# Split contexts kept in DRAM, direct moves of head outputs, swapped norm buffers and more weight splitting on ScalarE in a two-block cross-attention kernel

### What does this kernel compute?

```python
# block 0
x = x + cross_attention(layer_norm(x), ctx, wq1, wk1, wv1, wo1, bias_k1, bias_v1)   # 16 heads of 128
x = x + cross_attention(layer_norm(x), ctx, wq2, wk2, wv2, wo2, bias_k2, bias_v2)
x = x + gelu(layer_norm(x) @ w_fc1 + b_fc1, approximate=False) @ w_fc2 + b_fc2
# block 1
q, k, v = heads(layer_norm(x) @ q_w + q_b), heads(ctx @ k_w + k_b), heads(ctx @ v_w + v_b)  # 16 heads of 32
attn = softmax(where(mask, q @ k.T / sqrt(32), finfo.min))
hidden = (attn @ v) @ cproj_w + cproj_b + x
out = hidden + gelu(layer_norm(hidden) @ fc_w + fc_b, approximate=True) @ proj_w + proj_b
```

### Which lines change?

- The first block writes each of the 8 contexts, once split, to DRAM (`c_parts`), 16 stores. Block 1 loads the two parts from there, and GpSimd's `split_context` is gone.
- SyncE moves `heads_out` into `attnT` directly, in four transfers a step at the end of its iteration, and `y_parts` is gone. ScalarE waits for these four before it writes the next `heads_out`.
- Norm 8 and norm 9 trade buffers; the second half's outputs go to `hT0`, so that their moves wait for the queries (`q1_mm`) instead of for the first half's projection (`c_mm`).
- The high parts of the MLPs' `a` tiles are made by ScalarE, as those of the `b` tiles are.
- At the start: `x` comes in two transfers, the four first key products stand ahead of the first query product, ScalarE loads two function tables ahead of their use, and the first norm is passed on chunk by chunk.
- Tiles for block 1's projection and second MLP come one by one.

```diff
-    for h in range(HG):
-        add(-1, "k", 0, h)
-        add(-1, "q", 0, h)
+    for kind, h in (("k", 0), ("k", 1), ("q", 0), ("k", 2), ("k", 3), ("q", 1), ("q", 2), ("q", 3)):
+        add(-1, kind, 0, h)
...
-        add(T_ATT1 + 14, "1c", 0, j)
-        add(T_ATT1 + 30, "1c", 1, j)
+        add(T_ATT1 + 12 + j, "1c", 0, j)
+        add(T_ATT1 + 29 + j // 2, "1c", 1, j)
...
-    return key[0] == "b" and key[1] % NF > 0
+    return key[0] == "b" and key[1] % NF > 0 or key[0] == "a" and key[1] % NF > 2
...
+SAVED = [4, 5, 6, 7, 20, 21, 22, 23]
...
-        attnT, heads_out = qT, qs[1]
+        attnT, heads_out = [qT, hT0], qs[1]
...
-            return 1 if li in (5, 9) else 0
+            return 1 if li in (5, 8) else 0
...
-8: (S.q1_mm, 8), 9: (S.c_mm, 2 * DC)
+8: (S.c_mm, DC), 9: (S.c_mm, 2 * DC)
...
+            def save_ctxT(i, p_):
+                sp.wait_ge(S.cT_lo, 2 * i + 2)
+                batch = stage_of(i // NB)[0] * NB + i % NB
+                sp.dma_start(c_dram[batch, :, p_], f32(ctxT[:, i % 2, p_, :])).then_inc(S.ctx_saved, 16)
...
             def load_ctxT(i):
...
+                if i >= 4 * GN:
+                    sp.wait_ge(S.ctx_saved, 32 * BATCH)
+                    for p_ in range(2):
+                        sp.dma_start(f32(ctxT[:, i % 2, p_, :]), c_dram[i - 4 * GN, :, p_])\
+                            .then_inc(S.ctxT_in[i % 2], 16)
+                    return
...
-            def save_heads(t):
-                sp.wait_ge(S.y_lo, t + 1)
-                sp.dma_start(y_dram[t], f32(heads_out[:])).then_inc(S.y_out, 16)
-            def load_heads(t):
-                b, j = divmod(t, 4)
-                sp.wait_ge(S.y_out, 16 * (t + 1))
-                if b >= NB:
-                    sp.wait_ge(S.c_mm, DC)
...
             def move_heads(t):
                 b, j = divmod(t, 4)
                 sp.wait_ge(S.y_lo, t + 1)
+                if b >= NB:
+                    sp.wait_ge(S.q1_mm, 8)
                 for i in range(HG):
                     r, a = slice(i * HD1, (i + 1) * HD1), j * ROWS + b % NB * LQ
-                    sp.dma_start(f32(attnT[r, :, a:a + LQ]), f32(heads_out[r, :, i * LQ:(i + 1) * LQ]))\
+                    sp.dma_start(f32(attnT[b // NB][r, :, a:a + LQ]), f32(heads_out[r, :, i * LQ:(i + 1) * LQ]))\
                         .then_inc(S.at_in, 16)
...
             for s in range(NS + BEHIND):
                 if s + 1 < NS:
                     load_k(s + 1)
-                if s >= BEHIND + 1:
-                    save_heads(s - BEHIND - 1)
...
-                if s >= BEHIND + 1:
-                    load_heads(s - BEHIND - 1)
                 load_jobs(jobs_due(T_ATT1 + s - 1) + STAGE)
-            move_heads(NS - 1)
+                if s >= BEHIND:
+                    move_heads(s - BEHIND)
...
-            extra += [(T_ATT1 + 4 * (b - 2) + 2.2, 2, second_context, b) for b in range(2, BATCH)]
...
-            keys(0)
-            keys(1)
+            for n in range(4):
+                keys(n)
             queries(0, 0)
...
             def value_sum1_high(s):
                 act.wait_ge(S.a_mm, s + 1)
                 if s:
-                    act.wait_ge(S.y_out, 16 * s)
+                    act.wait_ge(S.at_in, 64 * s)
...
             act.wait_ge(S.eps_ready, 1)
+            nc.scalar.activation(stat[:, 13:14], eps, ACT.Square).then_inc(S.table_a, 1)
+            context_high(0)
             norm_square(0)
-            context_high(0)
+            nc.scalar.activation(stat[:, 14:15], eps, ACT.Sqrt).then_inc(S.table_a, 1)
             norm_std(0)
...
                 for F in range(NF):
+                    if F + 3 < NF:
+                        tile_high(("a", NF * m + F + 3))
                     if F + 2 < NF:
                         gelu_high(NF * m + F + 2)
...
                     if F + 1 < NF:
-                        second_high(NF * m + F + 1)
+                        tile_high(("b", NF * m + F + 1))
```

More of the change, by code:

```diff
@@ L154, in job_list @@
         add(T_MLP[0] + NF - 2 + j // 2, "1q", j)
-        add(T_ATT1 + 14, "1c", 0, j)
-        add(T_ATT1 + 30, "1c", 1, j)
+        add(T_ATT1 + 12 + j, "1c", 0, j)
+        add(T_ATT1 + 29 + j // 2, "1c", 1, j)
     F = NF
-    for t in (("a", F), ("a", F + 1), ("b", F), ("a", F + 2)):
-        add(T_ATT1 + 20, *t)
+    for k, t in enumerate((("a", F), ("a", F + 1), ("b", F), ("a", F + 2))):
+        add(T_ATT1 + 20 + k, *t)
     for f in range(1, NF):
@@ L174, in by_scalar @@
 def by_scalar(key):
-    return key[0] == "b" and key[1] % NF > 0
+    return key[0] == "b" and key[1] % NF > 0 or key[0] == "a" and key[1] % NF > 2
 POOL_HIGH = list(itertools.accumulate(not by_scalar(key) for _, key in JOBS))
+SCALAR_HIGH = list(itertools.accumulate(by_scalar(key) for _, key in JOBS))
 def jobs_due(step):
@@ L226, in build @@
     k_dram = nc.dram_tensor("k_parts", [NS, P, 2, LT], F32, kind="Internal").ap()
-    y_dram = nc.dram_tensor("y_parts", [NS, P, 2, ROWS], F32, kind="Internal").ap()
+    c_dram = nc.dram_tensor("c_parts", [BATCH, P, 2, TRA], F32, kind="Internal").ap()
     q_dram = nc.dram_tensor("q_parts", [BATCH, P, 2, 4, LQ], F32, kind="Internal").ap()
@@ L388, in build @@
         S.at_in = sem("at_in")
-        S.y_out = sem("y_out")
         S.k1_out = [sem(f"k1_out{k}") for k in range(2)]
@@ L403, in build @@
         S.cN_lo = sem("cN_lo")
+        S.x0_in = [sem(f"x0_in{k}") for k in range(2)]
+        S.table_a = sem("table_a")
         S.x_in = [sem(f"x_in{k}") for k in range(2)]
@@ L406, in build @@
         S.ctxT_in = [sem(f"ctxT_in{k}") for k in range(2)]
+        S.ctx_saved = sem("ctx_saved")
         S.ctxN_in = [sem(f"ctxN_in{k}") for k in range(DC)]
@@ L491, in ctxT_c, with parts_in @@
             return [ctxT[:, i % 2, p_, c * LT + t0:c * LT + t1] for p_ in range(2)]
+        def parts_in(i):
+            return S.ctxT_in[i % 2], 16 * 2 * GN + 32 * ((i - 4 * GN) // 2 + 1)
         def norm_half(li):
@@ L515, in hT_free @@
                 return S.q_mm, 16 * li
-            return {5: (S.s_mm, NU), 6: (S.up_mm, FF), 7: (S.q1_mm, 4), 8: (S.q1_mm, 8), 9: (S.c_mm, 2 * DC)}[li]
+            return {5: (S.s_mm, NU), 6: (S.up_mm, FF), 7: (S.q1_mm, 4), 8: (S.c_mm, DC), 9: (S.c_mm, 2 * DC)}[li]
         def lnb_free(li):
@@ L529, in o_bank, with q_bank @@
             return bank[O_LAST[c] if G == GN - 1 else M_BANK]
+        def q_bank(G, h):
+            return bank[(V_BANK[h] if G == 0 else M_BANK)][:, 0:ROWS]
         KEYS1 = [[0, 1], [2, 3], [], []]
@@ L586, in load_ctxT @@
                         sp.wait_ge(S.k_mm, HG * before + HG)
+                        if before in SAVED:
+                            sp.wait_ge(S.ctx_saved, 32 * (SAVED.index(before) + 1))
                     else:
@@ L589, in load_ctxT @@
                         sp.wait_ge(S.v1_mm, TC * (before - 4 * GN) + TC)
-                batch = stage_of(i // NB)[0] * NB + i % NB if i < 4 * GN else i - 4 * GN
+                if i >= 4 * GN:
[4 more added lines that the diff above has]
+                    return
+                batch = stage_of(i // NB)[0] * NB + i % NB
                 sp.dma_start(ctxT_raw[:, i % 2, 1, :], T["ctx"][batch, :, NAT:NAT + TRA]).then_inc(S.ctxT_in[i % 2], 16)
@@ L642, in load_k @@
                                  k_dram[s, :, k_part].rearrange("(i r) n -> r i n", i=HG)).then_inc(S.k3_in[s % 2], 16)
-            def save_heads(t):
-                sp.wait_ge(S.y_lo, t + 1)
-                sp.dma_start(y_dram[t], f32(heads_out[:])).then_inc(S.y_out, 16)
-            def load_heads(t):
-                b, j = divmod(t, 4)
-                sp.wait_ge(S.y_out, 16 * (t + 1))
-                if b >= NB:
-                    sp.wait_ge(S.c_mm, DC)
-                for i in range(HG):
-                    r, a = slice(i * HD1, (i + 1) * HD1), j * ROWS + b % NB * LQ
-                    sp.dma_start(f32(attnT[r, :, a:a + LQ]), y_dram[t, r, :, i * LQ:(i + 1) * LQ]).then_inc(S.at_in, 16)
             def move_heads(t):
@@ L689, in save_out @@
                 sp.dma_start(out[half, :, c * ROWS:(c + 1) * ROWS], x_c(half, c)).then_inc(S.out_saved[half], 16)
-            sp.dma_start(xT[:, 0], T["x"][0]).then_inc(S.x_in[0], 16)
+            for k in range(2):
+                a = slice(2 * k * ROWS, (2 * k + 2) * ROWS)
+                sp.dma_start(xT[:, 0, a], T["x"][0, :, a]).then_inc(S.x0_in[k], 16)
             load_jobs(1)
@@ L703, in _ @@
                 load_jobs(jobs_due(n - 1) + STAGE)
+                if n % 4 in (1, 2) and n // 4 in SAVED:
+                    save_ctxT(n // 4, n % 4 - 1)
                 if n % 4 == 0 and n // 4 + 1 in range(2, 4 * GN):
@@ L787, in split @@
                 if by_scalar(key):
-                    pool.wait_ge(S.wb_hi, key[1] - key[1] // NF)
+                    pool.wait_ge(S.wb_hi, SCALAR_HIGH[j])
                 else:
@@ L805, in convert_mask @@
                 nc.gpsimd.tensor_scalar(mask, mask, -1.0, FMAX, ALU.add, ALU.mult).then_inc(S.mask_ready, 1)
```

(86 more changed lines are left out.)

### What did one profiled run look like?

The page is one execution under the profiler, slowest core; times in us unless marked ns, Lnnn a source line. Parts: engine busy times, 40 slices in busy tenths (PEclk is TensorE's granted clock), DMA queues, the critical chain, the costliest instruction groups (busy, mean ns, idle before and its releaser), DMA issues.

```text
span 2254.4 us, 36915 instructions
## 1 busy us (share of the span) xinstructions
PE 2166.6 (96%) x12468; PEld 2099.9 (93%) x12468; DVE 1571.2 (70%) x3635; ACT 1216.6 (54%) x2900; POOL 895.8 (40%) x836
## 2 busy tenths in 40 slices
PE   7999999999999999999999999999999899888999
PEld 6999999999999999999999999998999888877999
DVE  6777688777778877776887777787455488668241
ACT  4555465555555555555555555555355476557343
POOL 4314444241444424134442423442577332231476
PEclk9999999999999999999999999999999999998999
DMA  4646454554645555464555546454443668665344
GB/s 137 137 90 136 102 126 102 109 136 85 149 97 120 102 121 127 82 151 101 113 103 125 122 86 148 104 111 81 114 146 108 175 187 222 183 173 167 101 121 115
DMA packets 162311, 282.68 MB, mean 125 GB/s; under 512 B 35408, under 2 KB 92880, under 8 KB 162128
## 3 DMA queue, kind: packets, MB, share of 16 engines
q1 hardware_dynamic: 162128, 280.32, 53.1%
HBM read 237.56 MB, written 29.47 MB: 118 GB/s over the span
## 4 chain that ended last, share of the span: by engine, by line
PE 79%; DMA 6%; POOL 4%; DVE 3%; SPq 3%; ACT 3%; issue 2%; ACTq 0%; POOLq 0%; DVEq 0%
PE bank L872 74%; DMA y_parts<-qs 3%; PE bank L960 3%; POOL mring L793 2%; SPq L656 2%; DMA ctxN_raw<-in_ctx 2%; SPq L641 1%; DVE ln_c L1591 1%; POOL mring L791 1%; DVE lnb L1584 1%; POOL ln_c L847 1%; PE bank L1140 0%; DMA stage<-in_fb 0%; ACT prob L1381 0%; DVE hT L1538 0%
## 5 line engine op out<-in xcount | busy, mean ns | idle before, releaser
L872 PE MATMUL bank<-ctxT,kring 128*128 128x362 f32 x3456 | 629.7, 330 | 1.1 <-DVE ctxT L1542 1.1
L872 PEld LDWEIGHTS bank<-ctxT,kring 128*128 128x128 f32 x3456 | 587.9, 190 | 3.3 <-issue 1.6
L791 POOL TENSOR_SCALAR mring<-stage 128x512 fp32r<-128x512 f32 x263 | 185.0, 704 | 864.5 <-PE bank L872 696.0
L793 POOL TENSOR_TENSOR mring<-stage,mring 128x512 fp32r<-128x512 f32 x325 | 447.0, 1376 | 110.7 <-ACT mring L1269 88.7
L872 PE MATMUL bank<-pT,ctxN 128*128 128x400 f32 (+1 forms) x2304 | 471.2, 352 | 0.2 <-DVE U L1542 0.2
L872 PEld LDWEIGHTS bank<-pT,ctxN 128*128 128x128 f32 (+1 forms) x2304 | 408.7, 189 | 1.7 <-issue 0.5
L872 PE MATMUL bank<-hT,mring 128*128 128x400 f32 x1608 | 322.1, 350 | 15.2 <-DVE hT L1538 9.0
L872 PEld LDWEIGHTS bank<-hT,mring 128*128 128x128 f32 x1608 | 296.6, 190 | 22.3 <-issue 13.2
L872 PE MATMUL bank<-U,mring 128*128 128x400 f32 x1536 | 303.2, 348 | 8.1 <-issue 6.3
L872 PEld LDWEIGHTS bank<-U,mring 128*128 128x128 f32 x1536 | 275.3, 188 | 10.3 <-issue 7.9
L1269 ACT ACTIVATE kT<-bank,cols 128x361 fp32r<-128x361 f32 (+1 forms) x288 | 160.7, 558 | 214.2 <-PE bank L872 214.2
(11 more groups left out here) (104 smaller groups left out, 2868.2 us busy)
## 6 DMA issues: line engine op xcount, KB each, us to landing
ctxT_raw<-in_ctx SPq DMA_DIRECT2D x72, 724.0 KB, 7.1
ctxN_raw<-in_ctx SPq DMA_DIRECT2D x256, 192.0 KB, 3.6
k<-k_parts SPq DMA_DIRECT2D x96, 181.0 KB, 3.4
stage<-in_wk SPq DMA_DIRECT2D x64, 256.0 KB, 4.4
stage<-in_wq SPq DMA_DIRECT2D x64, 256.0 KB, 4.1
stage<-in_wv SPq DMA_DIRECT2D x64, 256.0 KB, 4.0
stage<-in_wo SPq DMA_DIRECT2D x64, 256.0 KB, 2.7
stage<-in_fa SPq DMA_DIRECT2D x64, 256.0 KB, 2.6
```

Source lines behind the costliest of these rows:

```text
L791: nc.gpsimd.tensor_scalar(hi, src, 1.0, 1.0, ALU.mult, ALU.mult).then_inc(S.w_hi, 1)
L793: nc.gpsimd.tensor_tensor(lo, src, f32(hi), ALU.subtract).then_inc(S.w_ready, 1)
L872: mm = pe.matmul(dst, parts_l[a], parts_r[b], start=first and k == 0, stop=last and k == len(order) - 1)
```

### How fast was the old version?

| | |
|---|---|
| time, median of 3 runs | 2259.57 us (2258.48 to 2263.29) |
| the profiled execution: its time, its span | 2256.24 us, 2254.4 us |
| TensorE matmul busy | 2166.6 us (96%) |
| VectorE, ScalarE, GpSimd busy | 70%, 54%, 40% |
| mean granted TensorE clock | 0.986 |
| DMA, mean | 125 GB/s |
| chain that ended last, by engine | PE 79%, DMA 6%, POOL 4%, DVE 3%, SP queue 3%, ACT 3%, issue 2% |
| transfers of the heads' outputs | 31 into `y_parts` (median 430 ns to issue), 124 out of it (median 594 ns), median 2.2 us to landing |
| block 1's split by GpSimd of contexts 2 to 7 | 12 high parts of 798 ns, 12 low parts of 1746 ns |

### Did it help?

The kernel needs nearly the same time, 0.43% less.

| | before | after |
|---|---|---|
| median, 15 runs each | 2257.72 us (2251.59 to 2263.29) | 2248.74 us (2243.87 to 2252.76) |
| ratio, 95% interval | | 0.9957 (0.9948 to 0.9966) |
| profiled execution: time, span | 2256.24, 2254.4 us | 2248.41, 2246.6 us |

The kernel got 9 us faster (0.4%), where 25 us were forecast.

The account below looks back on a forecast made before the run. TensorE, its matmuls busy for 96% of the span, was taken to bound the kernel. Gains of 16, 7 and 4 us, less 2 us for new collisions, gave 2259.6 - 25 = 2235 us, 2224 to 2252 us in 8 of 10 cases.

Parts of the forecast that it names:

- The change removes no matmul and can gain idle time only.: Whole kernel: only TensorE's idle time (34.6, 11.3 and 15.8 us in three windows) and the lower granted clock can be gained.
- The attention gains 16 us: Block 1's attention: direct moves and buffer swap save 5.3 us, about half of ScalarE's 19.3 us, and 2 us of clock.
- Strongest way to the other side: Block 1's attention: moves ahead of the key load lengthen 31 steps by 1 us each, 2280 us; chance of slower 0.06.
- GpSimd's splitting was not waited for; stores and doubled loads fit.: Contexts: removing GpSimd's splitting brings nothing; the stores and doubled loads fit, as y_parts' traffic goes.
- The start gains 7 us.: Start: two more key products fill a 5.4 us wait; split x load, early tables and clock give about 2 us.
- The MLPs gain 4 us.: MLPs: of TensorE's 9.5 us wait for GpSimd's tiles in block 0's, 4 us gained, as ScalarE waits replace some.

### Why was the prediction wrong on the size?

Main cause of the measured outcome: in block 1's attention the change placed the four direct moves of a step's outputs ahead of the next step's key load in SyncE's order, behind a wait for the outputs' low part, and these outputs are one step newer than those that SyncE had waited for at this place before. The late loads gave back all that the rest of the change had won there. The attention took 312.8 us before and 312.6 us after; with nothing altered but the key load put ahead of the moves it took 293.6 us, and the kernel 2234.0 us instead of 2248.7 us. The 9 us that were measured come from outside the attention: by the two traces, whose spans differ by 7.8 us, 4.2 us at the start, 0.9 us in block 0's attention (not looked into), 2.1 us in block 0's MLP and what follows it, 0.4 us in the second MLP.

**"The change removes no matmul and can gain idle time only."** Right for the changed kernel: the attention's window of 305 us has 1490 matmuls and a granted clock of 0.93 in both. In the start's window TensorE was busy 3.7 us more, in the MLP's 4.7 us more, which is idle time filled.

**"The attention gains 16 us: 5.3 us of one late key load, about half of ScalarE's 19.3 us of waits for a store, 2 us of clock."** This is the step that failed (its terms add up to 17 us rather than 16): the attention gained 0.2 us. The waits it counted did shrink. ScalarE's went from 19.3 to 6.5 us, and the single late key load went; the buffer swap alone, in the kernel before, gained 6.5 us (ratio 0.9974, 0.9963 to 0.9984). But other waits took their place: TensorE's logits waited 11.9 us in four times at the start of a sequence, as far as the trace shows for queries whose load stands behind the moves, and 4.4 us in seven times for keys, together 16.3 us where it had been 9.4 us; VectorE's wait for logits rose from 13.0 to 29.8 us. No clock came back: it was 0.93 in both, with 34.6 us of idle time before and 36.3 us after. With the key load ahead of the moves the two waits of the logits fell to 4.6 us and the clock rose to 0.95.

That the direct moves save time, as four issues instead of five and no round trip, is not shown. Where the change put them they lost: with the outputs sent through DRAM again and all else kept, the kernel ran in 2240.1 us (0.9922, 0.991 to 0.9935), faster than the changed kernel. With the key load first they beat that route by 6.2 us, but the key load then also came 1.8 us earlier in the step (median 0.5 us after the last logits against 2.3 us). With direct moves and a key load at 2.2 us, the ratio was 0.9941 (0.9927 to 0.9955), no better than through DRAM.

**"Strongest way to the other side: the moves at the end of SyncE's iteration hold the next key load; 1 us a step makes 2280 us."** The mechanism was the one that acted, and was priced as all or nothing at 0.06. It acted together with the gains. But it took the place for what is new: before the change too, transfers of outputs stood there. New is that they are of outputs one step newer, whose low part comes only behind the last logits (in the step looked at, the first move was issued 1.5 us after these started). The order of SyncE's issues is read from the diff, and the hold could be summed: the wait for that low part, then four issues, 2.5 us, and then a landing of 3.4 us at the median. Over 30 steps of the trace of the change the keys are asked for 4.7 us (median) after the last logits start, and 0.5 us after with the order turned round. The cost of that is 19.0 us over 32 steps in the attention's traces, 0.6 us a step, and 0.0065 of the time by the ratios (about 15 us). Most of it is the wait and not the issues: with the wait alone ahead of the key load, and the moves behind it, the ratio was 0.9941 (0.9927 to 0.9955) against 0.9892 (0.9878 to 0.9906) with neither.

The Trainium skill, "DMA: Bandwidth & Descriptors", section "Rules for kernel authors", says to issue a transfer early, compute, and wait on its semaphore late. The traces agree: with the key load asked for some 4 us earlier in the step, TensorE's waits at the logits fell from 16.3 to 4.6 us. The Trainium skill, "Trainium Kernel Development and Optimization", section "Key Constraints", says that issuing from several engines only saves the sequencer's issue time; no run here moved an issue to another engine.

**"GpSimd's splitting was not waited for; stores and doubled loads fit."** Right as far as the traces go: GpSimd's busy time in the attention's window fell from 79.8 to 50.2 us with no gain seen from it. From 45 to 900 us, where all 16 stores are issued, TensorE was busy 846.6 us before and 846.7 us after. Key loads took 3.4 us to land in both.

**"The start gains 7 us."** Mis-sized: 4.2 us. The first product of probabilities and context came at 57.5 and 57.7 us in two traces of kernels with the old start and at 52.4 to 53.8 us in four with the new one. The two added key products did fill the 5.4 us wait for the norm, but TensorE waited 6.6 us in three waits for VectorE's low parts of keys, which had not been there, and the fourth key product ran at a granted clock of 0.51, the lower of the two levels (1.2 GHz), after 1.8 us of idle time.

**"The MLPs gain 4 us."** Mis-sized: 2.5 us in all. From the first GELU of block 0's MLP to block 1's first logits two traces with the old MLP took 199.0 us and four with the new one 196.4 to 198.7 us, so its 2.1 us could be 0.3 to 2.6 us. TensorE's waits for weight tiles in block 0's MLP fell only from 9.5 to 7.7 us. GpSimd's busy time fell, but it now waited 63.4 us there for ScalarE's high parts, where it had waited 34.2 us. No run changed this part or the start alone, so what each of their edits brought is not separated.

### What carries over to other kernels?

When one engine issues all transfers in program order, read for each moved transfer what it waits for, of which step that is, and what stands behind it; a wait that is late by nature (a step's output) belongs behind the loads of the next step, as the 19.0 us of the attention show. A wait that a change removes counts only if the next one in the same loop is not close behind: sum the new path from the releasing event to the need (here wait, 2.5 us of issues, 3.4 us of landing) and set it against the old one before crediting the gain. A way to the other side that can act together with the gains should be subtracted from them by its likely size, not kept as a rare case. And two runs show what a route is worth only if the loads that others wait for come equally late in both.

### What did the runs show that was not expected?

The first part of the hold cost most. With the wait alone ahead of it the key load came 2.2 us after the last logits instead of 0.5 us (medians), and that cost 0.0049 of 2258 us, some 11 us over 32 steps or 0.35 us a step. The four issues put it off to 4.7 us and added 0.0016, which is not clear of noise. SyncE's standing is no measure of the cost: it stood 123.8 us for outputs in the changed kernel, and with the key load first 18.9 us for outputs but 84.8 us for logits. And the route through DRAM, a store of 400 KB and four loads a step, showed no loss against direct moves where the key load came equally late.
